# A transformer block: queries and keys of all tokens projected first, values last

**Profiler page.** How to read it: one execution, slowest core, us unless ns; L and a number is a source line. 1 busy time by engine, 2 the same in 40 slices (tenths; PEclk the granted TensorE clock), 3 DMA queues, 4 the chain that set the end, 5 groups by cost and what they waited for, 6 DMA issues and landing times.

```text
span 1827.1 us, 38052 instructions
## 1 busy us (share of the span) xinstructions
PE 1700.0 (93%) x15122; PEld 816.7 (45%) x15122; DVE 1669.0 (91%) x2369; ACT 1369.6 (75%) x2554; POOL 504.8 (28%) x976
## 2 busy tenths in 40 slices
PE   6969999999999999887999999999999989999996
PEld 5633222232222322672223222232222479899996
DVE  5949999999999999658999999999999699999995
ACT  3349999999999999438999999999999422232222
POOL 2001222221222222001222222222212436666664
PEclk9979999999999999997999999999999999999998
DMA  5111011110111100311111011110111312222200
GB/s 170 46 68 32 30 31 38 39 42 30 32 39 37 42 30 13 120 58 48 38 38 42 30 33 39 41 38 30 35 39 29 127 61 70 70 70 70 72 13 18
DMA packets 52978, 89.02 MB, mean 49 GB/s; under 512 B 3264, under 2 KB 35392, under 8 KB 52800
## 3 DMA queue, kind: packets, MB, share of 16 engines
q1 hardware_dynamic: 52112, 85.01, 14.4%
q10 hardware_dynamic: 688, 1.58, 0.2%
HBM read 57.21 MB, written 29.36 MB: 47 GB/s over the span
## 4 chain that ended last, share of the span: by engine, by line
PE 50%; ACT 22%; issue 13%; DVE 10%; DMA 3%; POOL 1%; SPq 1%; ACTq 0%; DVEq 0%; POOLq 0%
PE acc L537 25%; ACT e_sb L713 21%; PE slot L506 7%; PE slot L390 7%; PE acc L390 5%; PE acc L557 4%; DMA stk<-qk_parts 1%; DVE nm L947 1%; PE slot L598 1%; POOL hqT_lo L796 1%; DVE e_sb L1027 1%; DVE e_sb L1028 1%; DVE e_sb L1023 1%; DMA v_sb<-in_x 1%; DVE ost L958 1%
## 5 line engine op out<-in xcount | busy, mean ns | idle before, releaser
L947 DVE TENSOR_REDUCE nm<-slot 128x1 f32<-128x1024 f32 x1024 | 1179.0, 1211 | 24.5 <-PE slot L506 24.5
L713 ACT ACTIVATE e_sb<-slot,nm 128x1024 f32<-128x1024 f32 x1024 | 1141.1, 1114 | 43.8 <-DVE nm L947 43.8
L537 PE MATMUL acc<-e_sb,vp 64*64 64x512 f32 x8192 | 1067.3, 594 | 39.4 <-ACT ost L728 38.6
L506 PE MATMUL slot<-stq,stk 64*64 64x512 f16 x4096 | 423.3, 398 | 36.8 <-DMA stk<-qk_parts 22.3
L506 PEld LDWEIGHTS slot<-stq,stk 64*64 64x64 f16 x4096 | 119.1, 104 | 704.0 <-ACT e_sb L713 647.7
L537 PEld LDWEIGHTS acc<-e_sb,vp 64*64 64x64 f32 x8192 | 283.5, 133 | 193.6 <-issue 92.2
L1174 POOL TENSOR_TENSOR dlt<-nm 128x4 f32<-128x4 f32 x128 | 25.7, 201 | 695.6 <-DVE nm L947 695.6
L713 ACT ACTIVATION_READ_ACCUMULATOR e_sb<-slot,nm 128x1 f32 x1024 | 197.4, 193 | 0.0
L1165 POOL TENSOR_TENSOR vp<-v_sb,fac 128x512 f32<-128x512 f32 x128 | 133.6, 1043 | 10.0
L796 POOL TENSOR_TENSOR hqT_lo<-e_sb,hqT_hi 128x640 fp32r<-128x640 f32 x64 | 120.5, 1903 | 51.8 <-ACT hqT_hi L647 51.8
L749 ACT COPY e_sb<-slot 128x256 f32<-128x256 f32 x32 | 11.9, 373 | 162.0 <-PE slot L568 162.0
(11 more groups left out here) (195 smaller groups left out, 1769.6 us busy)
## 6 DMA issues: line engine op xcount, KB each, us to landing
stk<-qk_parts SPq DMA_DIRECT2D x128, 128.0 KB
o_heads<-ost SPq DMA_DIRECT2D x64, 256.0 KB, 3.5
v_sb<-o_heads SPq DMA_DIRECT2D x8, 2048.0 KB, 8.3
qk_parts<-e_sb SPq DMA_DIRECT2D x32, 256.0 KB, 2.1
stq<-qk_parts SPq DMA_DIRECT2D x128, 64.0 KB
v_sb<-in_x SPq DMA_DIRECT2D x12, 512.0 KB, 9.2
out<-e_sb SPq DMA_DIRECT2D x32, 128.0 KB, 1.7
e_sb<-in_x SPq DMA_DIRECT2D x4, 512.0 KB, 10.0
```

Of the source, the lines that this page charges most:

```text
L506: mm = pe.matmul(slot[s][side * VD:(side + 1) * VD, c * 512:(c + 1) * 512], stk[c * 64:c * 64 + 64, h % 2, i * P + side * VD:i * P + (side ...
L537: mm = pe.matmul(acc[half * VD:(half + 1) * VD, c * 512:(c + 1) * 512], vp[rows, g % 3, gi, half, :], e_v[rows, j % ERING, n0:n0 + 512], s ...
L713: act.activation(e_v[:, j % ERING, half * 1024:(half + 1) * 1024], slot[u % 3][:, :], ACT.Exp, bias=nm[:, g % 4, i, half:half + 1], accum_ ...
L947: dve.tensor_reduce(nm[:, g % 4, i, half:half + 1], slot[u % 3][:, :], AX.X, ALU.max, negate=True).then_inc(maxed.sem)
```

**Old kernel.**

- time, median of 3 runs: 1830.85 us (1830.39 to 1833.01)
- the profiled execution: time, span: 1828.42 us, 1827.1 us
- busy in the span: PE, DVE, ACT, POOL: 93%, 91%, 75%, 28%
- PE busy, 200 to 300 us (attention): 96.14 us; DVE 99.06, ACT 98.64
- PE busy, 115 to 130 us; granted clock: 4.44 us; 0.50
- PE busy, 815 to 830 us; granted clock: 3.05 us; 0.68
- idle before the output projection's first matmuls: 3.1 us, of which 2.1 ended by a load of x

**Task.**

```python
# x (2, 2048, 256); 16 heads, key size 16, value size 64; FFN 256 -> 704 -> 256
mod = (silu(c) @ wmod).reshape(2, 6, 1, 256)
sa, ca, ga, sb, cb, gb = (mod[:, n] for n in range(6))
ga, gb = (2 * (g >= 0) - 1) * maximum(abs(g), 0.25)       # for g = ga, gb
h = layernorm(x) * (1 + ca) + sa
q, k, v = einsum(h, wq), einsum(h, wk), einsum(h, wv)      # per head
sim = einsum('bnkh,bmhk->bnhm', q, k) / 4
attn = softmax(sim, axis=1)                                # o = attn @ v, then wo
x = x + ga * out_proj(attn @ v)
h = layernorm(x) * (1 + cb) + sb
# FFN: weights and inputs rounded to fp4 in blocks of 16, then dequantised
x = x + gb * fp4_linear(silu(fp4_linear(h, w_gate)) * fp4_linear(h, w_up), w_down)
```

**Modification.** Preparation now does the queries and keys of all four groups first, then the values of 12 tiles (`EARLY`), then turns the FFN weights; the values of the last four tiles are made beside the first four score tiles. Each group's tokens have a buffer of their own (`hT` by group), the parts have two sets, and the weights' high parts have a place of their own. Tokens are transposed two groups ahead, for the second batch's first two groups in the tail of the first attention; normalising is done on GpSimd except for each batch's first group. In the first preparation statistics come before the modulation columns, and loads are in another order; the projection's first loads are issued earlier, in the last attention tiles.

```diff
         def prepare_pe(b):
-            turn_tokens(b, 0)
             if b == 0:
+                turn_tokens(0, 0)
                 bounds()
             for g in range(NG):
                 pe.wait_ge(*tok_low.past(b * NG + g))
-                if g == 0:
-                    pe.wait_ge(*wqk_low.past(b))
+                if b == 0 and g == 0:
+                    pe.wait_ge(*wqk_low.past(0))
                 for r in range(4):
-                    ...
-                if g + 1 < NG:
-                    turn_tokens(b, g + 1)
-                if b == 0 and g == 0:
-                    pe.wait_ge(*wv_low.past(0))
-                for i in range(GROUP):
-                    ...
+                    queries_keys(b, g, r)
+                    if b == 0 and g == 0 and r == 1:
+                        turn_tokens(0, 1)
+                if g + 2 < NG:
+                    turn_tokens(b, g + 2)
+            if b == 0:
+                pe.wait_ge(*wv_low.past(0))
+            for i in range(EARLY):
+                for c in range(2):
+                    values(b, i, c)
+                if b == 0 and i == 3:
+                    mod_rows_pe()
+            if b:
+                turn_down()
+            else:
+                turn_gate_up()
...
                         if j < JT:
                             scores(b, j, half)
+                        if j < NT - EARLY:
+                            values(b, EARLY + j, half)
                         if j >= LAG:
                             attend(b, 2 * (j - LAG) + half)
+                    if b + 1 < B and j in (JT + 3, JT + 5):
+                        turn_tokens(b + 1, (j - JT) // 2 - 1)
...
         def prepare_dve(b):
...
             for g in range(NG):
+                if g + 2 < NG:
+                    stats(b, g + 2)
                 for r in range(4):
+                    part_dve(b, g, r)
+                    if b == 0 and g == 0 and r == 1:
+                        low_tokens(0, 1)
+                if g + 2 < NG:
+                    low_tokens(b, g + 2)
+            for i in range(EARLY):
+                take_values_dve(b, i)
+                if b == 0 and i == 3:
                     mod_rows_dve()
+                for s in range(2 * i, min(2 * i + 2, 18)):
+                    weight_step(b, s)
...
         def prepare_pool(b):
-            inverse_root(b, 1)
             if b == 0:
+                inverse_root(0, 1)
+                normalise(pool, 0, 1)
                 pool.wait_ge(*ratio_made.past(0))
                 pool.tensor_tensor(bound[:, 1], bound[:, 0], quarter4[:, :, :], ALU.pow).then_inc(root_made.sem)
+            for g in range(2, NG):
+                inverse_root(b, g)
+                normalise(pool, b, g)
+            if b == 0:
                 pool.wait_ge(*wv_high.past(0))
-                low(pool, wv_lo[:, :, :], wv_s[:, :, :], wv_hi[:, :, :]).then_inc(wv_low.sem)
-            for g in range(NG):
-                if g + 2 < NG:
-                    inverse_root(b, g + 2)
+                for k in range(2):
+                    for c in range(0, HV, 256):
+                        ins = low(pool, wv_lo[:, k, c:c + 256], wv_s[:, k, c:c + 256], wv_hi[:, k, c:c + 256])
+                ins.then_inc(wv_low.sem)
...
         def sync_program():
             load_x(0, 0)
             load_qk_weights()
+            for g in range(1, NG):
+                load_x(0, g)
             sp.dma_start(wv_s[:, :, :], wv.rearrange("(k p) n -> p k n", p=P)).then_inc(got_wv.sem, 16)
-            load_x(0, 1)
+            sp.dma_start(wm[:, :, 512:1536], wm_d[:, :, 512:1536]).then_inc(got_mod2.sem, 16)
             sp.dma_start(wgu_r, wgu.rearrange("(t p) d -> p t d", p=P)).then_inc(got_gu.sem, 16)
-            load_x(0, 2)
-            load_x(0, 3)
...
+                    if j == JT - 8 and b + 1 < B:
+                        sp.wait_ge(*vp_made.past(b * JG + JG - 4))
+                        for g in range(NG):
+                            load_x(b + 1, g)
+                    if j in (JT - 8, JT - 4) and b == B - 1:
+                        q = (j - JT + 8) // 4
+                        sp.wait_ge(*vp_made.past(b * JG + JG - 4 + q))
...
+                        load_head_tokens(q)
+                    if j == JT and b == B - 1:
+                        sp.wait_ge(*vp_made.past(b * JG + JG - 2))
+                        for q in range(2):
+                            load_tokens(q)
...
         def vector_program():
...
             dve.tensor_copy(scb, sc4[:, 1].unsqueeze(3).to_broadcast([P, 2, B, P])).then_inc(c_silu.sem)
+            stats(0, 0)
+            normalise(dve, 0, 0)
             dve.wait_ge(*mod_mm.past(0))
```

More of the change, by code:

```diff
@@ L28 @@
 ERING = 8
+EARLY = 12
 FCH = 6
@@ L58, in bank_uses @@
 def bank_uses():
-    table = []
+    tables, lasts = [], []
     for b in range(B):
-        uses = []
-        for g in range(NG):
-            uses += [("qk", (b * NG + g) * 4 + r) for r in range(4)]
-            uses += [("v", (b * NT + g * GROUP + i) * 2 + c) for i in range(GROUP) for c in range(2)]
-            if b == 0 and g == 0:
[L68 to L72, removed]
+        early = [("qk", (b * NG + g) * 4 + r) for g in range(NG) for r in range(4)]
+        early += [("v", 2 * b * NT + n) for n in range(8)]
+        early += [("rows", n) for n in range(4)] if b == 0 else []
+        early += [("v", 2 * b * NT + n) for n in range(8, 2 * EARLY)]
+        early += [("gu", n) for n in range(6)] if b == 0 else [("dn", n) for n in range(4)]
+        order = [(use, t % 4) for t, use in enumerate(early)]
+        order += [(("v", 2 * b * NT + n), 2 + n % 2) for n in range(2 * EARLY, 2 * NT)]
+        table, last = {}, [None] * 4
+        for use, q in order:
+            table[use] = (q, last[q])
+            last[q] = use
+        tables.append(table)
+        lasts.append(last)
+    return tables, lasts
 def adaln_block(nc, x, cT, wmod, wq, wk, wv, wo, wgu, wd, out):
@@ L166, in adaln_block @@
         tmp = region(v_sb, 8064, B, 2, D)
[L167 to L174, removed]
+        x_v = region(v_sb, 0, NT, D)
+        hT_at = [4096, 6144, 8192, 14336]
+        hT = [region(e_sb, at, 2, 512) for at in hT_at]
+        hT_lo = [place(f"hT_lo{g}", [P, 2, 512], E_AT + at * 4, F32R) for g, at in enumerate(hT_at)]
+        hT_hi = [place(f"hT_hi{g}", [P, 2, 512], E_AT + (at + 1024) * 4, F32R) for g, at in enumerate(hT_at)]
         wq_lo = place("wq_lo", [P, 2, 256], WQ_AT, F32R)
@@ L178, in adaln_block @@
         wv_lo = place("wv_lo", [P, 2, HV], WV_AT, F32R)
-        xn_r = region(e_sb, 8192, 2, GROUP, D)
-        part_r = e_sb[:, 10240:12288].bitcast(F16).rearrange("p (r a n) -> p r a n", r=4, a=2)
-        wsq = [region(e_sb, 13312, 2, 256), region(e_sb, 13824, 2, 256)]
+        xn_r = region(e_sb, 0, 2, GROUP, D)
+        part_r = [e_sb[:, at:at + 2048].bitcast(F16).rearrange("p (r a n) -> p r a n", r=4, a=2) for at in (10240, 12288)]
+        wsq = [region(e_sb, 2048, 2, 256), region(e_sb, 2560, 2, 256)]
         x_t = x.rearrange("(b t p) d -> b p t d", p=P, t=NT)
@@ L232, in adaln_block @@
         got_x = [tally(f"got_x{g}", 16) for g in range(NG)]
-        part_out = [tally(f"part_out{r}", 16) for r in range(4)]
+        part_out = [[tally(f"part_out{p}_{r}", 16) for r in range(4)] for p in range(2)]
         stack_in = [tally(f"stack_in{s}", 128) for s in range(2)]
@@ L265, in adaln_block, with quarter_read @@
         rstd2_made = tally("rstd2_made")
[L267 to L273, removed]
+        uses, last_uses = bank_uses()
+        def quarter_read(use):
+            kind, n = use
             if kind == "qk":
@@ L282, in quarter_read, with quarter_of, normalised @@
             return dn_turned.past((0, 2, 3, 5)[n])
-        first_v = {(b, i): next(t for t, u in enumerate(uses[b]) if u == ("v", 2 * (b * NT + i)))
-                   for b in range(B) for i in range(NT)}
-        turn_of = [{u: t for t, u in enumerate(uses[b])} for b in range(B)]
+        def quarter_of(b, kind, n):
+            return quarter[uses[b][kind, n][0]]
+        def normalised(b, g):
+            return xn_made.past(b * (NG - 1) + g - 1) if g else xn_first.past(b)
         def load_x(b, g):
-            sp.dma_start(x_of(b)[:, g * GROUP:(g + 1) * GROUP, :],
+            sp.dma_start(x_v[:, g * GROUP:(g + 1) * GROUP, :],
                          x_t[b][:, g * GROUP:(g + 1) * GROUP, :]).then_inc(got_x[g].sem, 16)
@@ L349, in sync_program @@
                             qk_d[b, r // 2, :, rows * P:(rows + 1) * P, g * 512:(g + 1) * 512].rearrange("a p n -> p a n"),
-                            part_r[:, r]).then_inc(part_out[r].sem, 16)
-                for r in range(4):
-                    sp.wait_ge(*part_out[r].past(b * NG + NG - 1))
+                            part_r[g % 2][:, r]).then_inc(part_out[g % 2][r].sem, 16)
+                for p in range(2):
+                    for r in range(4):
+                        sp.wait_ge(*part_out[p][r].past(b * NG // 2 + 1))
```

(227 more changed lines are left out.)

137 lines of the change are left out of this document (40 added, 97 removed).

**Outcome.** About level: a run takes 0.48% less time than it did.

The kernel with the change takes 1821.92 us (median of 5 runs, 1821.63 to 1823.0), beside 1830.85 us for the kernel before (5 runs of the same sessions, 1827.97 to 1833.01). The ratio is 0.9952, with a 95% interval of 0.9938 to 0.9967. So it is faster by 8.9 us, or half a per cent, but still 12.9 us above the upper end of the forecast range of 1783 to 1809 us.

What follows compares the result with a forecast made beforehand. It took PE's serial products and the parts' round trip to bound the preparations before each batch's scores. Wins of 24, 22 and perhaps 2 us, less 5.6, net 42, taken as 38: 1793 us, range 1783 to 1809.

Steps and rivals of the forecast that it cites:

- the sum's waiting for the token groups: Preparations: turns and waits 8 us in the first batch, about 4.5 us of waiting for groups three and four in the second.
- queries and keys first: Second preparation: the 22 us round trip starts after 16 products (22 us) and lies wholly under 24 value products (33 us).
- Start near 741: Second batch's preparation starts near 741 us, since its tokens are turned in the first attention's tail; first score near 803.5.
- About 4.5 of waiting for the third and fourth token groups: Second preparation: about 4.5 us of waiting, beside products 16 and 33 us included; first score near 803.5, 24 us won.
- First score near 98 to 100: First batch: start stays at 31.1, products 16, turns and waits 8, VectorE some 39, turned weights 3; 22 us won.
- Given back 5.6 us: First scores: four tiles' value copies, 4 x 0.69 = 2.8 us on VectorE in each batch, 5.6 us in all.
- Earlier loads win perhaps 2: Attention's end: loads issued earlier win perhaps 2 us.
- the right danger: GpSimd normalising about 4 us, 12 us group chain serial ahead of all values: about 1842 us; chance of slower 0.03.
- The terms of the sum: Whole kernel: 24 us won in the second batch, 22 in the first, 5.6 given back, perhaps 2 from loads; net 42.

**Why the prediction was wrong.**

The forecast was 1793 us, that is 38 us won; the change won 8.9. The step that failed is the sum's waiting for the token groups: 8 us of turns and waits in the first batch, about 4.5 us of waiting in the second, and 1.5 us for the first attention's tail between. The main cause is the move of the normalisation to GpSimd, which stands in the chain that TensorE waits for; the sum has no term for its price there. With the change TensorE waited 26.6 us ahead of the six groups of transposes concerned, three in each batch, and 7.7 us with normalising on VectorE. With normalising put back on VectorE and all else of the change kept, the kernel took 1796.84 us, 25.1 us less than with the change. That this lies within the forecast's range of 1783 to 1809 does not make the rest of the sum right: the loss at the first scores, below, is still there.

- That queries and keys first hide the trip of their half-precision parts out to memory and back as stacks: right. Before, TensorE was idle for 11 us ahead of the second batch's first score, waiting for the stacks; after, the stacks do not end any wait there, and the second preparation, from the last attention product to the first score, fell from 88.2 to 71.5 us.
- "Start near 741", with tokens of the second batch turned (transposed) in the first attention's tail at almost no cost: wrong. The transposes of the second group stand in TensorE's queue ahead of the last 16 attention matmuls, and they waited 4.04 us for GpSimd. The first attention ended at 745.94 us (739.50 before), although it had started 2 us earlier; from its first product to its last it took 8.6 us more. With normalising on VectorE it took 2.5 us more than before.
- "About 4.5 of waiting for the third and fourth token groups" in the second batch: too little. Those two waits were 3.82 and 5.00 us, and slow work behind them came on top: 12 matmuls, two of its products, took 4.19 us in place of the 2.73 of before. From last attention product to first score the sum had 803.5 - 741 = 62.5 us; measured were 71.5 us, and 790.96 - 728.47 = 62.5 us with normalising on VectorE. So the sum fits a kernel whose normalisation takes 1.4 us a group; the two waits there were 0.95 and 3.01 us.
- "First score near 98 to 100" in the first batch: measured 113.37. The sum put 8 us for turns and waits of the groups; the three waits alone were 2.92, 4.86 and 5.93 us. So the values, which by its terms start at 31.1 + 16 + 8 = 55.1, started at 67.13, and at 54.41 with normalising on VectorE. From there to the first score the sum has 39 + 3 = 42 us (its terms add to 97.1), and 46.2 were measured; these 4 us GpSimd's normalisation does not explain, since with normalising on VectorE it was 47.5. The first score is then at 101.95.
- "Given back 5.6 us" at the first scores, for the copies of the late values on VectorE: mis-sized. First score to first attention product went from 16.2 us to 22.6 and 23.0 us, so 13.2 us were given back. The sum counted the copies on VectorE and took TensorE to have room; but there a half score tile plus a value product is 0.34 + 1.59 = 1.93 us on TensorE, where one half tile followed the other after about 1.13 before. With the value products spread over seven score tiles in place of four, the kernel took 1820.47 us, only 1.5 us less, since VectorE's maxima of the scores and its copies then held the first attention product.
- "Earlier loads win perhaps 2" at the end of the attention: the load of x did leave the chain of waits ahead of the output projection, but the attention up to the projection became only 0.5 us shorter. GpSimd's scaling of the projection weights by the gate took its place: 8.33 us from 1434.00 in the chain of waits after, then 1.38 us more on the same engine, and then the projection.
- The forecast named the right danger and undervalued it: it said that normalising on GpSimd could take about 4 us, with a chain of 12 us a group run serially, and that the kernel would then take about 1842 us, and gave the slow side 3 chances in 100. GpSimd took 4.83 to 5.60 us, and the three longest steps of the chain 13.2, 14.8 and 16.3 us. So the condition came about, but not its 1842 us: the kernel did not end slower than before, since the trip through memory was hidden all the same and the second preparation fell by 16.7 us.

The missing time can be added up. The terms of the sum come to 42 us, from which it took 4 for all longer waits together. Against these terms, the first preparation fell 13.5 us short (8.5 won, 22 forecast), the first attention 7.1 (8.6 lost, 1.5 allowed), the second preparation 9.0 (71.5 against 62.5) and the first scores 7.6 (13.2 against 5.6). With normalising on VectorE the first three recover 11.4, 6.1 and 9.0 us (the first score at 101.95, the attention 603.9 us long in place of 610.0, then 62.5 us), while the first scores stay at 22.6 and 23.0 us. So GpSimd's share of the shortfall is 26 to 27 us, and the first scores' 7 to 8. What would win the latter back stays open.

The Trainium skill's page GPSIMD Engine Reference, section 4.1 (Engine selection), sends elementwise work to VectorE, puts two-input operations on GpSimd at about half its speed and calls one-input operations "roughly line-rate". The advice agrees with these runs; the line-rate does not: the normalisation, one tensor input with a mean and a scale per partition, took 1.21 us for 128x256 on GpSimd (4.83 / 4) and 0.35 us on VectorE (1.38 / 4), and the measurement decides.

**What to carry to other kernels.**

Before work moves to an idle engine, ask whether it stands in a chain that a full engine waits for, and price it on the new engine: here a normalisation that took 3.5 us more in each of six chain steps cost 25 us, while GpSimd was idle 71% of the time and VectorE had idle stretches at that very place (8.29 us ahead of one split of tokens). Work moved "beside" another stage has to be added to each engine's pace there, TensorE's too: half a score tile with a value product took TensorE 0.34 + 1.59 us, where half tiles alone had come every 1.13 us. And a transpose put early into TensorE's queue holds all that stands behind it when its input is late: here 16 attention matmuls, for 4.04 us.

**What the runs showed of the hardware.**

- A subtraction and a multiplication with two per-partition scalars in one instruction, 128x256 f32 in SBUF, takes about 1.21 us on GpSimd and 0.35 us on VectorE. Two of the six GpSimd groups of four took 5.54 and 5.60 us instead of 4.83; beside both VectorE did its token split of 1.23 us (32.09 and 735.58), an operation on SBUF operands alone. With the weight quantisation moved beside it on VectorE, the third group of GpSimd took 6.27 us. Whether VectorE is the cause, and how, isn't tested here.
- Waits of a few microseconds could cost TensorE twice: after the wait of 5.00 us eight transposes took 1.97 us and 12 matmuls 4.19 us, against 1.09 and 2.79 us at the same place with normalising on VectorE. From 769 to 771 us, in the transposes, the granted clock was 0.50 with the change, the lower of its two levels of 1.2 and 2.4 GHz; with normalising on VectorE it was 1.00 from 744.8 to 750 us, behind a wait of 3.01 us. The length of the wait alone does not decide it in these rows: behind a wait of 2.92 us, at 26.60 with the change, the transposes took 1.97 us and the granted clock was 0.50. The mean from 750 to 775 us was 0.80 with the change, a mean over both levels. The same group of turns and products, with normalising on VectorE, lies from 745 to 752 us, where 725 to 750 and 750 to 775 us both show 1.00. With the change:

```profile
750.00:775.00 25.00, 16.18 (x61) 12.80 (x60) 9.40 (x19) 10.17 (x15) 11.56 (x10) 0.80 0.36 114
```

and with normalising on VectorE (the columns are us, then busy us and instructions of PE, PE's loads, DVE, ACT and POOL, granted clock, DMA share and GB/s):

```profile
725.00:750.00 25.00, 21.04 (x115) 15.41 (x108) 17.47 (x41) 15.30 (x23) 2.02 (x2) 1.00 0.45 135
750.00:775.00 25.00, 25.00 (x111) 20.60 (x110) 16.89 (x27) 7.88 (x13) 0.00 (x0) 1.00 0.32 108
```
